# Attention scores handed to their readers bank by bank instead of in pairs of banks

### What is the reference?

```python
Q = jnp.einsum('bhsd,hde->bhse', xh, Wq)      # K and V likewise; xh is x split into 16 heads of 8
scores = jnp.einsum('bhsd,bhtd->bhst', Q, K) * scale
scores = jnp.where(causal, scores, NEG_INF)
attn = jax.nn.softmax(scores, axis=-1)
out = jnp.einsum('bhst,bhtd->bhsd', attn, V)
cat = out.transpose(0, 2, 1, 3).reshape(b, s, e)
scrambled = cat.transpose(0, 2, 1).reshape(b, s, e)
return scrambled @ W_O
```

### What was edited?

A unit still takes a pair of banks, but each bank is signalled, waited for, read and freed by itself. There are two maxima and two exponentials per unit, 44 of each per group. Where one head spans both banks, the maximum of its first bank goes to a new tile, `m_first`, and one minimum per group joins the two negated maxima. The causal mask's matmul is in the bank that holds the diagonal. The counts in the waits elsewhere are doubled. Cut to its core:

```diff
+        m_first = [carve("A", tiles // 2 * A_PER_GROUP).rearrange("p (t j) -> p t j", j=A_PER_GROUP) for _ in range(2)]
+        def pieces(j, many, n, bank):
+            if many == 1:
+                return slice(j, j + 1), BANK * bank, min(n, BANK * (bank + 1))
+            return slice(j + bank * many // 2, j + (bank + 1) * many // 2), 0, n
-        def place(use, n_pairs, *readers):
+        def place(use, n_pairs, *readers, by_bank=False):
-            last_on[i] = [readers[k:k + 2] for k in range(0, len(readers), 2)]
+            whole = [readers[k:k + 2] for k in range(0, len(readers), 2)]
+            first = [(done, count - 1) for done, count in whole] if by_bank else whole
+            last_on[i] = (first, whole)
-                place(("a_sc", k), 3, "a_max", k + 1)
+                place(("a_sc", k), 3, "a_max", 2 * k + 2, by_bank=True)
-                place(("a_wsc", s), 3, "a_exp", s + 1)
+                place(("a_wsc", s), 3, "a_exp", 2 * s + 2, by_bank=True)
-            def pair(*use):
-                for done, count in before[use] or []:
-                    w.wait_ge(S[done], count)
+            def pair(*use, bank=1):
+                if before[use]:
+                    for done, count in before[use][bank]:
+                        w.wait_ge(S[done], count)
             def a_scores(k):
...
+                for bank in range(2):
+                    heads, c0, c1 = pieces(j0, many, n, bank)
+                    ps = pair("a_sc", k, bank=bank)
+                    for j in range(heads.start, heads.stop):
+                        slot, at = slot_of(g, j), apart * (j - j0)
+                        w.wait_ge(stack_in[slot], STACK_DMAS * 16 * (g // 3 + 1))
+                        last = e.matmul(ps[:, at + c0:at + c1], QS[slot][0:ROWS, P * qt:P * (qt + 1)],
+                                        KS[slot][0:ROWS, c0:c1], start=True, stop=True)
+                        if c1 == n:
+                            last = e.matmul(ps[:, at + n - P:at + n], ident_b, mask_rows, start=False, stop=True, skip_group_check=True)
+                    last.then_inc(S["a_sc"], 1)
             def a_weigh(s):
...
+                for bank in range(2):
+                    heads, c0, c1 = pieces(j0, many, n, bank)
+                    ps = pair("a_wsc", s, bank=bank)
+                    for j in range(heads.start, heads.stop):
...
+                        last = e.matmul(ps[:, at + c0:at + c1], KS[slot][0:ROWS + PARTS, q0:q0 + P],
+                                        QS[slot][0:ROWS + PARTS, q0 + c0:q0 + c1], start=True, stop=True)
+                        if c0 == 0:
+                            last = e.matmul(ps[:, at:at + P], ident_b, mask_cols, start=False, stop=True, skip_group_check=True)
+                    last.then_inc(S["a_wsc"], 1)
             def a_maximum(k):
...
+                for bank in range(2):
+                    heads, c0, c1 = pieces(j0, many, n, bank)
+                    to = m_first[g % 2][:, qt - tiles // 2, heads] if c1 < n else m_neg[g % 2][:, qt, heads]
+                    w.wait_ge(S["a_sc"], 2 * k + bank + 1)
+                    e.tensor_reduce(to, banks[:, pair_of["a_sc", k], BANK * bank:BANK * (bank + 1)].rearrange(
+                        "p (j n) -> p j n", j=heads.stop - heads.start)[:, :, 0:c1 - c0], AX_X, ALU.max, negate=True).then_inc(S["a_max"], 1)
             def a_maxima_split(g):
...
+                upper = m_neg[g % 2][:, tiles // 2:tiles, :]
+                e.tensor_tensor(upper, upper, m_first[g % 2], ALU.min).then_inc(S["a_mstep"], 1)
             def a_exp(s):
...
+                for bank in range(2):
+                    heads, c0, c1 = pieces(j0, many, n, bank)
+                    w.wait_ge(S["a_wsc"], 2 * s + bank + 1)
+                    e.activation(pt_ring[quad % 2][:, heads, c0:c1],
+                                 banks[:, pair_of["a_wsc", s], BANK * bank:BANK * (bank + 1)].rearrange(
+                                     "p (j n) -> p j n", j=heads.stop - heads.start)[:, :, 0:c1 - c0], ACT.Exp,
+                                 scale=float(A_DIM) ** -0.5).then_inc(S["a_exp"], 1)
```

More of the change, by code:

```diff
@@ L124, in build @@
         banks = ctx.enter_context(nc.psum_tensor("banks", [P, 4, PAIR], F32))
-        ARENA = 37 * PAIR + 128
+        ARENA = 37 * PAIR + 160
         arena = sb("arena", [P, ARENA])
@@ L294, in build @@
                     place(("a_out", b), 3, "a_y", b + 1)
-        last_on[3] = [("a_acc", a_groups)]
+        last_on[3] = ([("a_acc", a_groups)], [("a_acc", a_groups)])
         turns.n = 0
@@ L363, in a_scores @@
                 n = P * (qt + 1)
-                ps = pair("a_sc", k)
                 w.wait_ge(S["masks_b"], 1)
[L366 to L374, removed]
+                for bank in range(2):
[9 more added lines that the diff above has]
+                    last.then_inc(S["a_sc"], 1)
             def a_maxima_out(g):
@@ L384, in a_weigh @@
                 q0, n = P * kt, seq - P * kt
-                ps = pair("a_wsc", s)
                 w.wait_ge(S["ones_out"], 16 * RING)
[L387 to L395, removed]
+                for bank in range(2):
+                    heads, c0, c1 = pieces(j0, many, n, bank)
+                    ps = pair("a_wsc", s, bank=bank)
+                    for j in range(heads.start, heads.stop):
+                        slot, at = slot_of(g, j), apart * (j - j0)
+                        w.wait_ge(rows_in[slot], 16 * (g // 3 + 1))
+                        last = e.matmul(ps[:, at + c0:at + c1], KS[slot][0:ROWS + PARTS, q0:q0 + P],
[3 more added lines that the diff above has]
+                    last.then_inc(S["a_wsc"], 1)
             def a_gather(g, kt):
@@ L400, in a_gather @@
                 w.wait_ge(S["va_set"], 2)
-                w.wait_ge(S["a_exp"], g * UNITS + last_unit[kt] + 1)
+                w.wait_ge(S["a_exp"], 2 * (g * UNITS + last_unit[kt] + 1))
                 if kt == 0 and g:
@@ L623, in a_maximum @@
                 n = P * (qt + 1)
-                w.wait_ge(S["a_sc"], k + 1)
                 if g >= 2:
                     w.wait_ge(S["a_mlo"], g - 1)
-                e.tensor_reduce(m_neg[g % 2][:, qt, j0:j0 + many],
-                                banks[:, pair_of["a_sc", k], :].rearrange("p (j n) -> p j n", j=many)[:, :, 0:n],
-                                AX_X, ALU.max, negate=True).then_inc(S["a_max"], 1)
+                for bank in range(2):
[4 more added lines that the diff above has]
+                        "p (j n) -> p j n", j=heads.stop - heads.start)[:, :, 0:c1 - c0], AX_X, ALU.max, negate=True).then_inc(S["a_max"], 1)
             def a_maxima_split(g):
@@ L633, in a_maxima_split @@
                 mp = m_parts[g % 2]
-                w.wait_ge(S["a_max"], (g + 1) * UNITS)
+                w.wait_ge(S["a_max"], 2 * (g + 1) * UNITS)
+                upper = m_neg[g % 2][:, tiles // 2:tiles, :]
+                e.tensor_tensor(upper, upper, m_first[g % 2], ALU.min).then_inc(S["a_mstep"], 1)
+                w.wait_ge(S["a_mstep"], 4 * g + 1)
                 w.wait_ge(S["a_mT"], max(0, g - 1))
                 e.tensor_copy(mp[:, :, 0, :], m).then_inc(S["a_mstep"], 1)
-                w.wait_ge(S["a_mstep"], 3 * g + 1)
+                w.wait_ge(S["a_mstep"], 4 * g + 2)
                 w.wait_ge(S["a_mlo"], g)
                 e.tensor_tensor(m_rest, m, mp[:, :, 0, :], ALU.subtract).then_inc(S["a_mstep"], 1)
-                w.wait_ge(S["a_mstep"], 3 * g + 2)
+                w.wait_ge(S["a_mstep"], 4 * g + 3)
                 e.tensor_copy(mp[:, :, 1, :], m_rest).then_inc(S["a_mstep"], 1)
-                w.wait_ge(S["a_mstep"], 3 * g + 3)
+                w.wait_ge(S["a_mstep"], 4 * g + 4)
                 e.tensor_tensor(mp[:, :, 2, :], m_rest, mp[:, :, 1, :], ALU.subtract).then_inc(S["a_mlo"], 1)
@@ L864, in a_exp @@
                 n, quad = seq - P * kt, g * tiles + kt
-                w.wait_ge(S["a_wsc"], s + 1)
                 w.wait_ge(S["a_gather"], max(0, quad - 1))
-                e.activation(pt_ring[quad % 2][:, j0:j0 + many, 0:n],
-                             banks[:, pair_of["a_wsc", s], :].rearrange("p (j n) -> p j n", j=many)[:, :, 0:n], ACT.Exp,
-                             scale=float(A_DIM) ** -0.5).then_inc(S["a_exp"], 1)
+                for bank in range(2):
[5 more added lines that the diff above has]
+                                 scale=float(A_DIM) ** -0.5).then_inc(S["a_exp"], 1)
             def a_copy_sums(g):
@@ L1179, in load_stacks @@
                     q, k = parts_dram[b, 0, h], parts_dram[b, 1, h]
-                    w.wait_ge(S["a_wsc"], max(0, (g - 2) * UNITS))
+                    w.wait_ge(S["a_wsc"], max(0, 2 * (g - 2) * UNITS))
                     w.wait_ge(S["parts0_out"], PARTS * 16 * (b + 1))
```

### Where does the old version spend its time?

The page is one execution under the profiler, slowest core; times in us unless marked ns, Lnnn a source line. Parts: engine busy times, 40 slices in busy tenths (PEclk is TensorE's granted clock), DMA queues, the critical chain, the costliest instruction groups (busy, mean ns, idle before and its releaser), DMA issues.

```text
span 2189.6 us, 74554 instructions
## 1 busy us (share of the span) xinstructions
PE 1985.9 (91%) x33032; PEld 1351.4 (62%) x33032; DVE 1623.7 (74%) x1635; ACT 1294.5 (59%) x1547; POOL 1382.3 (63%) x1403
## 2 busy tenths in 40 slices
PE   4899898699989999999999999998999999999986
PEld 1344444367666677666766666766667766666764
DVE  5666551688787788868887788878887887888762
ACT  1355455566755676657666665665667665765642
POOL 1000000899787779778876796878777967787720
PEclk7799999799999999999999999999999999999998
DMA  3141100123233223332233222232222332222221
GB/s 102 47 127 35 43 24 21 33 70 74 68 79 72 66 64 78 84 72 65 61 81 84 72 64 63 62 86 77 72 66 65 82 82 69 65 62 61 65 65 44
DMA packets 133633, 146.27 MB, mean 67 GB/s; under 512 B 60600, under 2 KB 75196, under 8 KB 132544
## 3 DMA queue, kind: packets, MB, share of 16 engines
q1 hardware_dynamic: 133312, 141.51, 25.8%
HBM read 30.51 MB, written 5.44 MB: 16 GB/s over the span
## 4 chain that ended last, share of the span: by engine, by line
DVE 37%; PE 28%; POOL 11%; issue 9%; ACT 8%; SPq 5%; DMA 1%; DVEq 0%; POOLq 0%; ACTq 0%
DVE arena L722 8%; DVE ss L714 5%; DVE arena L763 5%; SPq L1266 4%; POOL arena L1107 4%; DVE arena L627 4%; DVE arena L753 4%; PE banks L409 3%; DVE mx_t L749 3%; PE banks L481 3%; PE banks L576 3%; PE banks L392 2%; POOL arena L1115 2%; PE banks L472 2%; PE banks L512 2%
## 5 line engine op out<-in xcount | busy, mean ns | idle before, releaser
L1107 POOL TENSOR_TENSOR arena<-arena,tab_sl 128x512 f32<-128x512 f32 x384 | 548.0, 1458 | 35.0 <-ACT arena L916 28.5
L1115 POOL TENSOR_TENSOR arena<-arena 128x1024 f32<-128x1024 f32 x192 | 494.1, 2594 | 0.0
L945 ACT ACTIVATE arena<-arena 128x1024 f32<-128x1024 f32 x96 | 101.6, 1058 | 531.4 <-DVE arena L753 531.4
L722 DVE TENSOR_TENSOR arena<-arena,rn 128x1024 f32<-128x1024 f32 x192 | 355.7, 1893 | 80.1 <-POOL rn L1083 80.1
L472 PE MATMUL banks<-w_qkv,arena 128*128 128x512 f32 x768 | 357.6, 609 | 7.4 <-ACT arena L908 5.5
L539 PE MATMUL banks<-arena 64*64 64x32 f32 x12288 | 249.4, 225 | 34.8 <-DVE arena L753 34.6
L481 PE MATMUL banks<-ident,arena 128*128 128x128 f32 x1536 | 234.7, 310 | 48.1 <-DVE arena L763 30.0
L539 PEld LDWEIGHTS banks<-arena 64*64 64x64 f32 x12288 | 238.3, 137 | 49.2 <-DVE arena L753 39.9
L627 DVE TENSOR_REDUCE arena<-banks 128x1 f32<-128x1024 f32 (+7 forms) x176 | 175.2, 1027 | 106.3 <-PE banks L373 105.9
L481 PEld LDWEIGHTS banks<-ident,arena 128*128 128x128 f32 x1536 | 198.3, 160 | 68.5 <-DVE arena L763 47.3
L472 PEld LDWEIGHTS banks<-w_qkv,arena 128*128 128x128 f32 x768 | 139.6, 191 | 158.4 <-issue 149.9
(11 more groups left out here) (108 smaller groups left out, 3153.6 us busy)
## 6 DMA issues: line engine op xcount, KB each, us to landing
arena<-arena SPq DMA_DIRECT2D x1512, 64.0 KB
arena<-parts_dram SPq DMA_DIRECT2D x64, 144.0 KB
w_qkv<-Wqkv SPq DMA_DIRECT2D x6, 1024.0 KB, 5.3
parts_dram<-arena SPq DMA_DIRECT2D x12, 256.0 KB, 3.0
w_o<-Wo SPq DMA_DIRECT2D x6, 512.0 KB
w_qkv<-Wqkv SPq DMA_DIRECT2D x6, 512.0 KB, 4.6
arena<-X SPq DMA_DIRECT2D x24, 128.0 KB
arena<-X SPq DMA_DIRECT2D x24, 127.0 KB
```

Of the source, the lines that this page charges most:

```text
L722: e.tensor_tensor(to, to, rn[n // 2 % 2][:, n % 2, HEADS * m:HEADS * (m + 1)].unsqueeze(2).to_broadcast([P, HEADS, HEAD_DIM]), ALU.mult).t ...
L1107: e.tensor_tensor(qk_sw[:, m, :].rearrange("p (h d) -> p h d", d=HEAD_DIM)[:, :, d:d + HALF], raw[:, m, :].rearrange("p (h d) -> p h d", d ...
L1115: e.tensor_tensor(to, to, qk_sw[:, m, :], ALU.add).then_inc(S["rs"], 1)
```

### What were the times without the change?

| what | value |
|---|---|
| median of three runs | 2194.61 us |
| the profiled execution's own time | 2191.42 us |
| its span in the profile | 2189.6 us |
| TensorE matmul, busy over the span | 1985.9 us (91%) |
| VectorE, busy over the span | 1623.7 us (74%) |
| ScalarE, busy over the span | 1294.5 us (59%) |
| maxima, line 627: count, busy | 176, 175.2 us |
| exponentials, line 867: count, busy | 176, 150.0 us |
| first exponential to start of the last | 73.0 to 371.2 us |

### What was predicted before the run?

It took TensorE as busiest in the middle, its 20.4 us idle about the most to regain; 3 to 6 us gained there against up to 4 us at the start and about 4 at the end: near plus 2, so 2196 us, between 2180 and 2212.

### Faster or slower?

The kernel now needs 1.5% less time.

The changed kernel takes 2162.94 us in the median of six runs (2156.57 to 2167.57), against 2195.84 us for the kernel before in the runs beside it. The ratio is 0.985, with a 95% interval of 0.9823 to 0.9877: about 33 us faster. The profiled execution took 2164.83 us, with a span of 2163.0 us.

The account below looks back on a forecast made before the run.

Parts of the forecast that it names:

- the gain of the middle: Middle of the first part, where groups overlap: quicker handover of banks was put at a gain of 3 to 6 us.
- a ceiling of 20.4 us: TensorE's idle time on record in the middle 210 us, taken as about the most a quicker handover could give back.
- the sum: Whole kernel: the middle's gain against the costs at both ends of the first part, put near plus 2 us.
- The cost of the longer reads: 176 units: 0.14 us more per pair of half maxima, 0.17 per pair of half exponentials; 25 us VectorE, 30 us ScalarE.
- 4 us on each end of the first part: Start: 30 units of maxima, up to 4 us more, partly hidden behind loads; last group: 22 units of exponentials, about 4.
- A longer read takes back much of what the earlier start gives: Middle, between gathers: VectorE's maxima run back to back in pairs, two in 2.36 us, so longer reads offset earlier starts.
- The strongest way to a faster kernel: Half the middle's 20.4 us returns, gathers hide longer reads at both ends: some 12 us sooner, 2182 us; faster by over 0.5%: 0.26.

### Why was the prediction wrong?

**The main cause of the outcome: TensorE waited for a pair of PSUM banks to come round, and by banks they come round sooner.** The kernel became 1.5% faster, 33 us (2162.94 against 2195.84). In the two traces the first part ends 29.5 us sooner, and the second, whose code is the same, takes 2.9 us longer. With the two halves read separately but started and freed together, the kernel took 2209.12 us, 17 us more than the 2192.29 before. With only the early start it took 2180.15 us, with only the early freeing 2183.01, with both 2162.94. At the full granted clock a group of four heads took 36.20 us before, 34.71 with the early start, 34.88 with the early freeing and 33.02 with both. Of the 25.6 us that the five groups of the middle lost, about 16 are this shorter round trip; about 10 came with the granted clock, which no longer fell there (worked out below).

**The step that failed: the gain of the middle, put at 3 to 6 us under a ceiling of 20.4 us.** The prediction took the 20.4 us in which no matmul was on record, out of 210 us, as about the ceiling, and held that longer reads would take back much of an earlier start. The five groups of the middle became 25.6 us shorter. The idle time on record there did fall by about half, from 19.4 to 9.3 us; the other 15.5 us came out of time that was on record as busy (176.1 to 160.6 us). So idle time of TensorE was no ceiling, for two reasons. First, the records of matmuls overlap (in the kernel before, one of 0.26 us starts at 182.54 us and the next at 182.63), so the tail of one can cover part of a stall. That fits what happened at an equal clock: when a group went from 36.20 to 33.02 us, recorded busy time fell too, from 32.39 to 31.35 us, though the matmuls were the same. Second, a low clock counts as work. In the kernel before, busy time by stretch shows TensorE fully busy right where the granted clock was at 0.50, its lower level of 1.2 GHz (PE is the second number, the clock the third from the end):

```profile
183.00:185.00 2.00, 1.45 (x11) 0.72 (x9) 1.24 (x2) 0.84 (x3) 0.00 (x0) 0.93 0.09 21
185.00:187.00 2.00, 2.00 (x11) 0.70 (x13) 1.68 (x2) 0.99 (x2) 0.00 (x0) 0.50 0.05 12
187.00:189.00 2.00, 2.00 (x18) 0.67 (x19) 0.14 (x1) 1.01 (x1) 0.00 (x0) 0.72 0.00 0
```

The waits of the weight loads point to more room than the idle time does: 20.0 us for exponentials in the score matmuls and 19.9 us for maxima in the weighing, in those 210 us. They don't measure the gain either: over the five groups the wait for maxima fell from 17.9 to 4.5 us, and that for exponentials only from 18.8 to 18.3. The Trainium skill, Perfetto Trace Analysis, section Identifying the Most-Contended Engine, says that matmul busy time is not a good measure of how close a kernel is to its roofline, that is, to its limit. The traces agree: the same work in the five groups was on record as 176.1 us before and 160.6 us after.

**The clock was left out of the sum.** In the profiled executions the granted clock of the middle was 0.94 before and 1.00 after. Four of the five groups before held a stretch at the lower level. With zero matmuls put ahead of the waits around a group's last maxima in the kernel before, plain groups took 36.22 us and the one with the second batch's projections 40.73 us at a clock of 1.00. By these the five groups would have taken 4 x 36.20 + 40.73 = 185.5 us without the dips, an estimate, so of the 25.6 us about 10 came from the clock and about 16 from the shorter round trip. That is the account of one execution; in the median of the whole kernel the zero matmuls gave a ratio of 0.9983 (0.9962 to 1.0003), so there the clock's share is not settled. In the kernel before the clock fell six times in the five groups: four times behind two waits of 0.49 and 0.55 us for the maxima, once behind one of 2.02 us for ScalarE's part in the projections, and once behind one of 0.89 us for exponentials. Not every such wait brought it down: the first of the five groups had the same 0.49 and 0.55 us and stayed at 1.00, and in the changed kernel, where no group of the middle is below 1.00, waits of 1.13 and 1.86 us went by without a fall. What decides it stays open. The Trainium skill, TensorE: Matmul & The Clock Gate, section "A second HAM failure mode: psum-queue depth-cycling", tells of another kernel whose matmuls cycle through PSUM banks with short idle gaps between their groups and whose clock swings between its two levels. The trace of the kernel before agrees, with falls from 1.00 to 0.50.

**The cost of the longer reads was right in kind and charged where it wasn't paid.** The prediction put 0.14 us on each maximum, 0.17 us on each exponential, which makes 25 and 30 us of work, and 4 us on each end of the first part. The durations on record did grow about so much (maxima from 176 x 1.027 to 352 x 0.587 us). But neighbouring reads overlap, and the engines' busy time grew by 9 us each: 175.2 to 184.3 us on VectorE, 150.0 to 159.0 on ScalarE. The split alone did make the kernel 17 us slower; in its trace the first part ended 9.5 us later. With early start and freeing the ends paid almost nothing: the first group's maxima were done 1.3 us later (the first of the next group followed at 65.26 us instead of 63.92), which was won back before the first group's sums were copied (124.22 us instead of 126.51); the last group, where ScalarE has only exponentials to read, took 20.69 us instead of 20.65. Its exponentials run on ScalarE in long rows, as the timeline of the kernel after shows: busier, and done as soon.

```profile
331.14 2.96 ACT L887 ACTIVATE arena<-banks 128x512 f32<-128x512 f32 x8 [0.65 <-PE banks L407]
334.75 4.92 ACT L887 ACTIVATE arena<-banks 128x512 f32<-128x512 f32 x12 [0.65 <-PE banks L407]
340.32 1.08 ACT L887 ACTIVATE arena<-banks 128x512 f32<-128x512 f32 x2 [0.65 <-PE banks L407]
```

**"A longer read takes back much of what the earlier start gives" failed too.** It took VectorE for the pace of the middle because pairs of maxima ran back to back. They did so in pairs only, and waited for matmuls between the pairs: VectorE was busy 128.69 of 210 us and had room for the 0.14 us. The waits ran through both engines: the program gives TensorE a fixed order, the weighing of a unit waited for the maximum of an earlier one to free its banks, and the scores waited for an exponential. The maxima's side counted most. By bank on that side alone the kernel took 2172.05 us (ratio 0.991), on the exponentials' side alone 2189.51 us (0.9997, no difference); TensorE's weight loads then still waited 19.5 us for maxima. Why the exponentials' side gives nothing alone, and 0.6% on top of the other, is not shown. The Trainium skill, Perfetto Trace Analysis, section Optimizing Scalar/DVE Operations, says that where ScalarE and VectorE have room but cause gaps on other engines, breaking up instructions may let work be completed sooner. Here it did with the early start, the early freeing or both (0.9939, 0.9951, 0.985), and broken up alone it cost time (1.0076).

**The other side.** The strongest way to a faster kernel was named: half of the idle time back, and 2182 us. Its direction was right and its size a good third of the 33 us. About half of the idle time on record did come back, 10.1 of 19.4 us; what was missing are the 15.5 us that had been on record as busy. The range ended at 2180 us because it allowed for idle time alone.

### What carries over to other kernels?

Where TensorE waits for a few buffers that its readers hand back, cost the round trip of one buffer (write, wait, read, wait) before the busy time of the readers: a reader with room may be split at a loss of its own and a gain for the ring, if its halves are started early or freed early, and best both; split alone, it cost time here. Try each side by itself: here one was worth 0.9% and the other nothing. And don't take idle time on record for the ceiling, and compare stretches at an equal granted clock, since matmul records can hide stalls and count a slow clock as work.

### What did the runs show of the hardware?

In the kernel before, the granted clock fell to its lower level behind some of TensorE's waits of 0.49 to 2.02 us and not behind others in that range, and a group with a single dip took 1.2 us longer: 36.20 us at 1.00, 37.36 at 0.95. Neighbouring reads of PSUM overlap on their engine: 176 maxima read in two halves each took 26 us more as a sum of durations, and 9 us more of VectorE's busy time. The second part of the program, the same code in all kernels, took from 1813 us (2166.5 - 353.58, with the scores and maxima alone handed over by bank) to 1829 us (2193.2 - 364.16, in the kernel before with zero matmuls added) in the profiled executions, so a difference of a few microseconds in the first part is read from the trace rather than from the whole time.
